# A limit of four loads in flight in an eight-core, three-layer graph kernel

## The diff under test

A load waits for one more thing before SP begins it: load i-4 must have landed. Each of the sixteen DMA engines adds one to a load's semaphore when its part is in, so the wait for a multiple of 16 is for all of them. The load of the parameters is not counted and does not wait itself; the older waits stay.

```diff
     RAW, SPLIT = 10, 20
+    IN_FLIGHT = 4
...
                     sp.wait_ge(x_own_taken, i - RAW + 1)
+                if i >= IN_FLIGHT:
+
+                    sp.wait_ge(raw_landed[(i - IN_FLIGHT) % RAW], ((i - IN_FLIGHT) // RAW + 1) * 16)
                 source = full[i] if i < FULL else first[i - FULL] if i < TILES else second[i - TILES]
                 sp.dma_start(raw[:, i % RAW, block_cols(i)], source).then_inc(raw_landed[i % RAW], 16)
```

## The computation

```python
def conv(x, a, eps, W, b):
    ax = a @ x
    h = ax + (1.0 + eps[0]) * ax
    for i in range(3):
        h = relu(h @ W[i].T + b[i])
    return h
merged = concatenate((conv(x, adj, eps1, W1, b1), conv(x2, adj, eps2, W2, b2)), axis=1)
out = layernorm(x + merged @ Wm.T + bm, axis=-1)
```

## The kernel as it stood

| what | us |
|---|---|
| time, median of 3 runs (lowest, highest) | 66.93 (66.5, 67.09) |
| span of the profiled execution, slowest of 8 cores | 67.2 |
| spans of the 8 cores | 63.1 to 67.2 |
| PE busy, of the span | 59.2 (88%) |
| ACT busy | 42.1 (63%) |
| DVE busy | 41.4 (62%) |
| SP's DMA queue, share of 16 engines' span | 65.8% |

### One profiled run, no edit

The page is one execution under the profiler, slowest core; times in us unless marked ns, Lnnn a source line. Parts: engine busy times, 40 slices in busy tenths (PEclk is TensorE's granted clock), DMA queues, the critical chain, the costliest instruction groups (busy, mean ns, idle before and its releaser), DMA issues.

```text
span 67.2 us, 973 instructions; the slowest of 8 cores (63.1 to 67.2 us)
## 1 busy us (share of the span) xinstructions
PE 59.2 (88%) x321; PEld 47.7 (71%) x321; DVE 41.4 (62%) x108; ACT 42.1 (63%) x105; POOL 3.5 (5%) x10
## 2 busy tenths in 40 slices
PE   5979969999999999971999999999999999999500
PEld 2323646556888888841877899999999999989400
DVE  0002566666999657703999999992687642038860
ACT  5302255467995555506999999993458965487650
POOL 1012120000000000070000000000000000000040
PEclk9999999999999999999855999999999999999999
DMA  0698999889999999999999999898200000000004
GB/s 0 199 291 170 282 296 307 230 265 346 342 366 294 296 325 314 278 259 337 383 356 306 319 270 297 226 218 225 75 0 0 0 0 0 0 0 0 0 0 156
DMA packets 6676, 13.49 MB, mean 201 GB/s; under 512 B 752, under 2 KB 2416, under 8 KB 6672
## 3 DMA queue, kind: packets, MB, share of 16 engines
q1 hardware_dynamic: 6624, 13.31, 65.8%
q0 software_dynamic: 48, 0.13, 0.6%
HBM read 13.18 MB, written 0.26 MB: 200 GB/s over the span
## 4 chain that ended last, share of the span: by engine, by line
PE 46%; DMA 38%; SPq 4%; ACT 4%; DVE 3%; issue 1%
DMA raw<-in_full 38%; PE ps_ax L432 24%; PE ps_half L432 13%; SPq L164 4%; PE ps_z L471 2%; ACT hi L202 2%; PE ps_m L482 1%; ACT hi L200 1%; PE ps_z L491 1%; PE ps_z L463 1%; PE ps_z L461 1%; DVE lo L310 1%; PE ps_z L462 1%; PE ps_half L491 1%; DVE y L335 1%
## 5 line engine op out<-in xcount | busy, mean ns | idle before, releaser
L202 ACT ACTIVATE hi<-raw 128x256 fp32r<-128x256 f32 (+1 forms) x43 | 20.8, 499 | 4.2 <-DMA raw<-in_full 4.1
L310 DVE TENSOR_TENSOR lo<-raw,hi 128x256 fp32r<-128x256 f32 (+1 forms) x43 | 22.6, 538 | 1.0
L432 PE MATMUL ps_ax<-hi 128*128 128x512 f32 (+1 forms) x62 | 20.3, 378 | 2.7 <-ACT hi L202 2.4
L200 ACT ACTIVATE hi<-raw 128x256 fp32r<-128x256 f32 x30 | 12.4, 412 | 10.8 <-DMA raw<-in_full 10.6
L432 PE MATMUL ps_ax<-lo,hi 128*128 128x512 f32 (+1 forms) x62 | 19.0, 356 | 0.0
L432 PE MATMUL ps_ax<-hi,lo 128*128 128x512 f32 (+1 forms) x62 | 18.9, 356 | 0.0
L305 DVE TENSOR_TENSOR lo<-raw,hi 128x256 fp32r<-128x256 f32 x31 | 13.0, 420 | 7.6 <-ACT hi L200 7.4
L432 PEld LDWEIGHTS ps_ax<-hi 128*128 128x128 f32 x62 | 11.5, 195 | 7.0 <-ACT hi L202 5.1
L432 PEld LDWEIGHTS ps_ax<-hi,lo 128*128 128x128 f32 x62 | 12.1, 195 | 1.8
L432 PEld LDWEIGHTS ps_ax<-lo,hi 128*128 128x128 f32 x62 | 12.0, 193 | 1.6
L432 PE MATMUL ps_half<-lo,hi 128*128 128x256 f32 x24 | 6.8, 283 | 0.0
(11 more groups left out here) (56 smaller groups left out, 43.4 us busy)
## 6 DMA issues: line engine op xcount, KB each, us to landing
raw<-in_full SPq DMA_DIRECT2D x20, 384.0 KB, 12.0
raw<-in_first SPq DMA_DIRECT2D x12, 256.0 KB, 7.7
raw<-in_second SPq DMA_DIRECT2D x12, 128.0 KB, 3.3
par<-in_params SPq DMA_DIRECT2D x1, 580.0 KB, 13.2
out<-y_out POOLq DMA_DIRECT2D x1, 128.0 KB, 2.1
out<-y_out SPq DMA_DIRECT2D x1, 128.0 KB, 1.7
```

Source lines behind the costliest of these rows:

```text
L200: nc.scalar.activation(hi[:, s, X0:A0], raw[:, r, X0:A0], ACT.Copy).then_inc(x_hi_ready, 1)
L202: nc.scalar.activation(hi[:, s, cols], raw[:, r, cols], ACT.Copy).then_inc(hi_ready, 1)
L310: nc.vector.tensor_tensor(lo[:, s, cols], raw[:, r, cols], hi[:, s, cols].bitcast(F32), ALU.subtract).then_inc(lo_ready, 1)
L432: return nc.tensor.matmul(dst, x_part[:, s, x], adj_part[:, s, cols], start=start, stop=stop, skip_group_check=reopened)
```

## Expected

The prediction took loads as the bound until tile 19, then TensorE. From 66.9 us, 1.7 us won (half the 3.5 us excess) less 0.7 us lost made a gain of 1.0 us: 65.9 us, range 64.2 to 69.0.

## On the chip

The kernel with at most four loads in flight takes 75.0 us (median; 73.78 to 75.31) against 66.9 us. Every core is later, not only the slowest: the spans run from 68.8 to 73.0 us where they ran from 63.1 to 67.2 us, and their mean rises from 64.3 to 71.0 us.

A forecast was written before the change was run, and what follows sets the result against it.

The forecast's parts named there:

- The loads set the pace until tile 19, TensorE after that.: Whole kernel: loads are the bound until tile 19 is done, then TensorE; no time of its own.
- 0.7 us for engines ahead that idle and for the small loads late on.: Loss taken off the gain: idling engines that are ahead, and late 128 KB loads held at 160 GB/s; 0.7 us.
- test for the 384 KB loads: At 384 KB loads: three queued loads give 3.4 to 4.5 us of work, longer than 2.2 us not transfer.
- The engine that lands last still has three loads queued, so the large loads lose nothing.: At 384 KB loads: the engine that landed last has 3.4 to 4.5 us queued and should not run dry.
- the strongest way to the other side: Lagging engine changes; four loads too shallow; 7% lower rate delays tile 16 by 2 us: 68.9 us; slower by over 1% 0.31.
- Half of the 3.5 us excess of the slowest core is won, since cores and engines ahead leave bandwidth to the laggards.: Core 4 ends 3.5 us behind an ordinary core; less spread and an earlier tile 16 win half, 1.7 us.
- The 12.0 us median to landing falls to 5 or 6 us without tiles arriving later.: Issue to landing of loads: the 12.0 us median is mostly queueing, falling to 5 or 6 us, tiles no later.

## Afterwards

### Why the prediction was wrong

The prediction was 65.9 us, a little faster; the kernel took 75.0 us, 12% slower by the medians. **The main cause is that four loads in flight hold too few bytes for their latency, above all at the 24 small loads.** With the limit on the 256 KB and 128 KB loads alone the best run took 72.52 us, 5.9 us over the kernel before; with it on the 384 KB loads alone the kernel took 70.06 us, 3.4 us over. With six in flight in place of four it took 68.66 us, with four small loads of twice the size 71.18 us, and with the added wait set so that it never holds a load back 66.42 us.

- **The loads set the pace until tile 19, TensorE after that.** Right for the kernel before, and no longer true after. The last load landed at 48.0 us before and at 55.6 us after (mean of the cores), and on the slowest core the chain of waits runs through DMA until 52.4 us. A path that the loads had left came back under them. The prediction read which stage was bound before, and didn't ask what rate each later stage would need.

- **0.7 us for engines ahead that idle and for the small loads late on.** This is the term that failed most. The prediction had the numbers: 3.3 us to landing, four at a time, 160 GB/s. It didn't go on to compare: a 128 KB load each 3.3/4 = 0.8 us stands against a half tile used up by TensorE every 0.72 us (six products of 0.12 us), and TensorE needs twelve of these in a row, right after twelve of 256 KB. Measured with the change: 0.75 us between landings for 128 KB, where it had been 0.54, and 1.05 us for 256 KB, where it had been 0.78. That makes 12 x 0.21 + 12 x 0.27 = 5.8 us, of the 7.6 us by which the last load is late. The 256 KB loads weren't costed at all. The prediction's own test for the 384 KB loads, three queued loads against 2.2 us that are not transfer, was not applied here: at its 265 to 351 GB/s three loads of 128 KB are only 1.1 to 1.5 us of transfer, and three of 256 KB 2.2 to 3.0 us. The measured times between landings are the latency over four (4.20/4 = 1.05; 2.95/4 = 0.74), so the limit itself set the pace of these loads.

- **The engine that lands last still has three loads queued, so the large loads lose nothing.** Wrong as well. The prediction itself named this as the strongest way to the other side: a 7% lower rate that delays tile 16 by 2 us on every core, 68.9 us. Load 16 landed at 30.6 us in place of 28.7, mean of the cores, 1.9 us late. Of this, 1.6 us were there at load 15, so it is the rate and not the load of the parameters, which is begun between the two. The 384 KB loads landed every 1.43 us, not every 1.28, a rate 10% lower, and alone they cost 3.4 us. A load's first and sixteenth engine land 1.9 us apart, and the next load is begun only after the sixteenth; an engine that was first has by then used up 1.9 us of the three loads that it had queued, and what is left may not cover the 2.2 us that a new load needs. Put that way the large loads were at risk with four and not with six, and six in flight brought load 19 back to 32.0 us (32.1 before). That it is the early engines that ran dry is worked out from these times; the traces don't name the engines, so it isn't shown.

- **Half of the 3.5 us excess of the slowest core is won, since cores and engines ahead leave bandwidth to the laggards.** Not seen, and there was less to win. The 3.5 us are those of the one profiled execution. In 20 other executions of the kernel before, the slowest core's span was 64.4 to 65.9 us, not 67.2, and in the median of them it was 0.85 us over the median core. The device time there was 1.7 to 1.8 us above the slowest span, so the profiled execution took some 69 us (an estimate), where the kernel's median is 66.9: the gain was sized on an execution slower than those it was taken off. The spread between the cores didn't shrink either: 3.7 to 4.9 us in the four executions after, against 1.0 to 2.7 us in those 20. The spread between the engines of one load did (1.9 us for 2.5 at 384 KB, 1.3 for 2.8 at 256 KB), but the last engine didn't land earlier for it: the first landed later.

- **The 12.0 us median to landing falls to 5 or 6 us without tiles arriving later.** The first half was right (6.1 us); the second wasn't. A shorter time to landing says that less is queued, not that more gets through.

How much of the cost is the wait for the slowest of sixteen engines? Of the 2.95 us of a 128 KB load with four in flight, 1.97 us pass from the issue to the first engine's landing and 0.98 us from the first to the sixteenth; of the 4.20 us at 256 KB, 2.88 and 1.32 us. So the time from the first engine to the last is a third of the latency. It can't be the whole cause: with every load still waiting for all sixteen, six in flight cut the time to 68.66 us, and four small loads of twice the size to 71.18 us. Its exact share stays open.

The Trainium skill, page "DMA: Bandwidth & Descriptors", section "Anatomy of one DMA — SWDGE (gpsimd) path", gives a DMA a fixed cost of about 2.0 us and, beyond it, its bytes at 436 GB/s (a fit for the path through GpSimd; these loads go through SyncE). By that, as an estimate from the page, a 128 KB load takes 2.3 us and four of them in flight give 228 GB/s; a 384 KB load takes 2.9 us. The traces agree that a load takes far longer than its bytes alone: the very first load, 384 KB with none ahead of it, had landed on all sixteen engines 3.4 us after its issue (mean of the cores), where 384 KB are 1.1 to 1.5 us of transfer at 265 to 351 GB/s. With four in flight and eight cores loading at once they differ from the page: 2.95 us at 128 KB, 4.2 at 256 KB and 5.7 at 384 KB, and 175 GB/s at 128 KB. The measured figures are the ones to go by.

### What to carry to other kernels

A limit on transfers in flight has to be sized in bytes against the latency: the time from issue to the last landing, over the number in flight, is the time between landings, and it must be shorter than what the consumer takes per tile, in each stage. The latency has to be taken with that many in flight: at 256 KB it rose from 4.2 to 6.0 us from four to six. A number that suffices for the largest loads need not suffice for smaller ones; here four cost 3.4 us at 384 KB and 5.9 us at the smaller loads, and six were free at 384 KB only. A long time from issue to landing in a profile need not be a fault: here 12.0 us went with 66.9 us and 6.1 us with 75.0 us. And a gain that is sized on the slowest core of one profile should first be looked for in the other executions.

### What the runs showed of the hardware

- With eight cores loading, a core got 175 GB/s with 0.5 MB of loads in flight, 275 to 298 with 1.6 MB, and 312 with 2.4 MB, where 3.9 MB gave 307 at the same load size. Loads of 256 KB before, at most ten in flight, came in at 334 GB/s.
- The DMA busy share shows a queue that is too short only weakly. Between 15 and 30 us the mean share of the eight cores was 1.00 before and 0.98 with four in flight, while the bytes fell from 321 to 281 GB/s; between 30 and 40 us the share fell from 1.00 to 0.87 and the bytes from 324 to 248 GB/s. The 3072-byte packets that began between 15 and 30 us took 170 ns in the mean, not 152, at the same median of 121 ns: some packets are longer (one in ten over 235 ns, not 178). Whether the missing time lies in these isn't shown, and why they are longer isn't known. The GB/s in the windows are to be read, not the share.
- The sixteen engines of one 384 KB load land 2.5 us apart in the mean with ten loads queued, more than the 1.3 us between two loads.
- TensorE's granted clock was 0.66 from 55 to 60 us on the slowest core after, behind 5 us in which it had been busy for 3.2.
